# A selective-scan decoder layer: the sums over states as accumulating transposes

## The diff under test

A state is no longer added by one product with the identity. Its four 128 x 128 squares are each turned (`is_transpose`) and added into `ysum`, which so holds the transposed sum. After 16 states ScalarE copies `ysum` to SBUF (`copy_sums`), TensorE turns the four squares back into the same bank (`turn_sums`), and VectorE reads them out as before. The copy stands at the third step of the next block, the turn at the fourth, the read-out at the fifth. TensorE doesn't add states in steps 1 to 4 of a block; from step 5 on it adds two in a step until it has caught up at step 8 (`summed`). For the last block of a batch row the read-out moves from step 2 to 4 of the next row, the output projection from 3 to 5, the residual addition from 5 and 6 to 7, and the layer norm behind it by one step or two.

```diff
--- before.py
+++ after.py
@@ -67,8 +67,8 @@
 
 AT = {
 
-    "last_y": 2, "out_proj": (3, 3), "x1": (5, 6),
-    "ln_a_stat": 7, "ln_a_root": 7, "ln_a_norm": 8, "ln_a_turn": 7, "ln_a_copy": 11, "x_bias": 10,
+    "y_copy": 2, "y_turn": 3, "read_out": 4, "out_proj": (5, 5), "x1": (7, 7),
+    "ln_a_stat": 8, "ln_a_root": 8, "ln_a_norm": 9, "ln_a_turn": 9, "ln_a_copy": 11, "x_bias": 10,
     "query": 10, "row_const": 14, "query_copy": 15,
 
     "score": ((15, 16, 17, 18), (19, 20, 22, 23), (28, 29, 30, 31), (37, 38, 39, 40)),
@@ -182,8 +182,8 @@
         ip_mm, res_mm, res_ev, conv_step, silu_ok, b_mm, b_ev, res_ok, dt_mm, sp_step, pos_ok, dt_ok, dtx_ok, tap_ok = (
             sem(n) for n in ("ip_mm", "res_mm", "res_ev", "conv_step", "silu_ok", "b_mm", "b_ev", "res_ok", "dt_mm", "sp_step",
                              "pos_ok", "dt_ok", "dtx_ok", "tap_ok"))
-        da_ok, u_ok, scan_ok, sum_ok, y_ok, yg_ok, op_mm, x1_ok = (
-            sem(n) for n in ("da_ok", "u_ok", "scan_ok", "sum_ok", "y_ok", "yg_ok", "op_mm", "x1_ok"))
+        da_ok, u_ok, scan_ok, sum_ok, yT_ok, back_mm, y_ok, yg_ok, op_mm, x1_ok = (
+            sem(n) for n in ("da_ok", "u_ok", "scan_ok", "sum_ok", "yT_ok", "back_mm", "y_ok", "yg_ok", "op_mm", "x1_ok"))
 
         q_mm, q_ok, c_mm, c_ok, s_mm, fill_ok, inv_ok, pick_ok, max_ok, nmax_ok, exp_ok, rinv_ok = (
             sem(n) for n in ("q_mm", "q_ok", "c_mm", "c_ok", "s_mm", "fill_ok", "inv_ok", "pick_ok", "max_ok",
@@ -425,6 +425,11 @@
                     act.wait_ge(sp_step, n + 2)
                     nc.scalar.activation(e, e, ACT.Ln, bias=1.0).then_inc(sp_step, 1)
 
+                def copy_sums(b, j):
+
+                    act.wait_ge(sum_ok, b * STEPS + NST * (j + 1))
+                    nc.scalar.copy(dtx[:, j % 2, :], ysum[:]).then_inc(yT_ok, 1)
+
                 def silus(m):
                     act.wait_ge(conv_step, (TAPS - 1) * (m * KI + KI))
                     for j in range(KI):
@@ -449,9 +454,13 @@
                             wait(act, scan_ok, b * STEPS + i - DS + 1)
                             nc.scalar.activation(da[i % DS][:], dt_[:, j % 2, :], ACT.Exp,
                                                  scale=a_neg[:, j, n:n + 1]).then_inc(da_ok, 1)
+                            if j > 0 and n == when["y_copy"]:
+                                copy_sums(b, j - 1)
                             for k in range(1, KI):
                                 if i == when["softplus"][k]:
                                     softplus(b, k)
+                        if att_ and i == when["y_copy"]:
+                            copy_sums(a, KI - 1)
                         if inp:
                             if i == when["ln_m_root"]:
                                 ln_root(act, 0, m)
@@ -575,7 +584,7 @@
 
                 def read_out(b, j):
 
-                    dve.wait_ge(sum_ok, b * STEPS + NST * (j + 1))
+                    dve.wait_ge(back_mm, b * KI + j + 1)
                     nc.vector.scalar_tensor_tensor(out=dtx[:, j % 2, :], in0=of_row(xs, b, j), scalar=d_skip[:, j:j + 1],
                                                    in1=ysum[:], op0=ALU.mult, op1=ALU.add).then_inc(y_ok, 1)
                     dve.wait_ge(y_ok, b * KI + j + 1)
@@ -610,13 +619,13 @@
                             wait(dve, sum_ok, b * STEPS + i - HS + 1)
                             nc.vector.tensor_tensor_scan(h[:, i % HS, :], da[i % DS][:], u[:, i % 2, :], 0.0,
                                                          ALU.mult, ALU.add).then_inc(scan_ok, 1)
-                            if j > 0 and n == 2:
+                            if j > 0 and n == when["read_out"]:
                                 read_out(b, j - 1)
                             for k in range(1, KI):
                                 if i == when["dt_add"][k]:
                                     add_softplus(b, k)
                         if att_:
-                            if i == when["last_y"]:
+                            if i == when["read_out"]:
                                 read_out(a, KI - 1)
                             for t in range(T):
                                 if i == when["x1"][t // 2]:
@@ -732,8 +741,38 @@
                     if i % NST == 0:
                         wait(pe, y_ok, b * KI + i // NST)
                     pe.wait_ge(scan_ok, b * STEPS + i + 1)
-                    nc.tensor.matmul(ysum[:], ident[:], h[:, i % HS, :], start=i % NST == 0,
-                                     stop=i % NST == NST - 1).then_inc(sum_ok, 1)
+                    n = i % NST
+                    for t in range(T):
+                        last = nc.tensor.matmul(ysum[:, t * P:(t + 1) * P], h[:, i % HS, t * P:(t + 1) * P], ident[:],
+                                                is_transpose=True, start=n == 0 and t == 0, stop=n == NST - 1 and t == T - 1)
+                    last.then_inc(sum_ok, 1)
+
+                def turn_sums(b, j):
+
+                    pe.wait_ge(yT_ok, b * KI + j + 1)
+                    for t in range(T):
+                        last = nc.tensor.transpose(ysum[:, t * P:(t + 1) * P], dtx[:, j % 2, t * P:(t + 1) * P], ident[:])
+                    last.then_inc(back_mm, 1)
+
+                def summed(n):
+
+                    return max(0, min(2 * (n - AT["y_turn"] - 1), n))
+
+                def sum_states(b, i, scan, att_):
+
+                    when = AT
+                    j, n = divmod(i, NST)
+                    if n == 0:
+                        if j > 0 or att_:
+                            sum_state(b, i - 1)
+                    elif n == when["y_turn"]:
+                        if j > 0:
+                            turn_sums(b, j - 1)
+                        elif att_:
+                            turn_sums(b - 1, KI - 1)
+                    if scan:
+                        for k in range(summed(n - 1), summed(n)):
+                            sum_state(b, NST * j + k)
 
                 def mamba_in(b, i, scan, att_):
 
@@ -907,10 +946,8 @@
                 def body(b, scan, inp, att_):
                     when = AT
                     for i in range(STEPS):
-                        if att_ and i == 0:
-                            sum_state(b - 1, STEPS - 1)
-                        if scan and i >= 1:
-                            sum_state(b, i - 1)
+                        if scan or att_ and i < NST:
+                            sum_states(b, i, scan, att_)
                         if att_:
                             attention(b - 1, i, scan, inp)
                         if scan:
```

## The program it belongs to

```python
def step(h, inp):
    x_t, dt_t, B_t = inp
    dA = jnp.exp(dt_t[:, :, None] * A[None])
    h = dA * h + dt_t[:, :, None] * B_t[:, None, :] * x_t[:, :, None]
    y_t = h.sum(-1) + D[None, :] * x_t
    return (h, y_t)
...
y = _selective_scan(x_ssm, dt, A, B_C, D)
y = y * jax.nn.silu(res)
return y @ W_out.T
...
x = x + attn(layernorm(x))     # the scan
x = x + xattn(layernorm(x))    # cross attention
x = x + ffn(layernorm(x))      # routed feed-forward
```

## The kernel as it stood

| | |
|---|---|
| time, median of 3 (range) | 1221.5 us (1217.8 to 1224.59) |
| the profiled execution: its own time | 1217.78 us |
| the profiled execution: span | 1216.0 us |
| TensorE busy with matmuls | 1012.2 us, 83% |
| VectorE busy | 676.0 us, 56% |
| GpSimd busy | 592.2 us, 49% |
| ScalarE busy | 436.8 us, 36% |
| mean granted TensorE clock | 0.913 of full speed |
| state sums (line 735), TensorE | 512 matmuls (two for each of 256 sums), busy 282.9 us |

### Profiler output for the unedited kernel

One profiled execution on the slowest core, in us unless ns is written; L12 is line 12 of the kernel. 1 busy time (PEld: TensorE's weight loads), 2 busy tenths in 40 slices (PEclk: granted clock), 3 DMA queues, 4 the chain that ended last, 5 costly groups with the idle time before them and its releaser, 6 DMA issues. The chain is left out here.

```text
span 1216.0 us, 15047 instructions
## 1 busy us (share of the span) xinstructions
PE 1012.2 (83%) x4572; PEld 688.7 (57%) x4573; DVE 676.0 (56%) x1097; ACT 436.8 (36%) x811; POOL 592.2 (49%) x481
## 2 busy tenths in 40 slices
PE   5778777899887989987889997797379999999980
PEld 2333224455553535554445565576368989999980
DVE  4287567786446778545876576233653333343333
ACT  2544553353624325453344442032312222322220
POOL 2275565743544556434586453220088833544505
PEclk9889988899988889989889999799579999999995
DMA  9340021000016000004400004000465333311304
GB/s 325 141 157 0 1 87 53 0 14 1 1 68 209 2 7 7 1 1 145 134 0 14 1 1 139 1 14 16 144 221 134 106 106 106 108 41 35 104 27 138
DMA packets 48949, 85.36 MB, mean 70 GB/s; under 512 B 6292, under 2 KB 38696, under 8 KB 46856
## 3 DMA queue, kind: packets, MB, share of 16 engines
q1 hardware_dynamic: 43032, 65.77, 16.2%
q0 software_dynamic: 5872, 19.02, 5.3%
HBM read 65.64 MB, written 14.55 MB: 66 GB/s over the span
## 5 line engine op out<-in xcount | busy, mean ns | idle before, releaser
L373 POOL TENSOR_TENSOR u<-dtx,b_all 128x512 f32<-128x512 f32 x256 | 327.5, 1291 | 271.5 <-DVE h L611 268.6
L611 DVE TENSOR_TENSOR_SCAN h<-da,u 128x512 f32<-128x512 f32 x256 | 308.6, 1217 | 193.6 <-ACT da L450 128.8
L735 PE MATMUL ysum<-h,ident 128*128 128x512 f32 x512 | 282.9, 658 | 75.7 <-DVE dtx L579 44.0
L450 ACT ACTIVATE da<-dt_,a_neg 128x512 f32<-128x512 f32 x256 | 173.9, 688 | 126.3 <-DVE h L611 125.4
L735 PEld LDWEIGHTS ysum<-h,ident 128*128 128x128 f32 x512 | 97.8, 208 | 187.6 <-issue 63.4
L885 PEld LDWEIGHTS pv<-pT,ctx_n 128*128 128x128 f32 (+1 forms) x832 | 104.7, 198 | 24.9 <-issue 21.6
L885 PE MATMUL pv<-pT,ctx_n 128*128 128x128 f32 (+1 forms) x832 | 106.2, 282 | 1.5 <-DVE x_all L672 1.5
L856 PE MATMUL pa<-ctx_t,xnT_a 128*128 128x401 f32 (+1 forms) x256 | 98.7, 514 | 1.9 <-ACT xnT_a L496 1.4
L1330 DVE TENSOR_TENSOR hid<-act_,ps_u 128x352 f32<-128x352 f32 x78 | 40.5, 521 | 85.6 <-ACT act_ L1184 85.6
L1184 ACT ACTIVATE act_<-ps_g 128x352 f32<-128x352 f32 x78 | 36.3, 466 | 103.0 <-PE ps_u L1441 103.0
L1466 PE MATMUL ps_y<-w_hi,hidT_hi 128*128 x234 | 70.6, 302 | 2.7 <-DVE hidT_lo L1344 2.7
(11 more groups left out here) (213 smaller groups left out, 1703.9 us busy)
## 6 DMA issues: line engine op xcount, KB each, us to landing
b_all<-b_dram SPq DMA_DIRECT2D x16, 1024.0 KB, 4.6
ctx_t<-in_ctxT SPq DMA_DIRECT2D x4, 1601.0 KB
ctx_n<-in_ctx SPq DMA_DIRECT2D x4, 1536.0 KB
ffn_sorted<-yg SPq DMA_DIRECT2D x1, 4992.0 KB, 22.5
ffn_sorted<-y_sb SPq DMA_DIRECT2D x39, 128.0 KB, 1.7
tok_in<-tok SPq DMA_DIRECT2D x35, 128.0 KB
mask<-in_mask SPq DMA_DIRECT2D x16, 200.1 KB, 2.5
w_raw<-in_w1T SPq DMA_DIRECT2D x4, 704.0 KB, 4.4
```

What stands on the lines that cost most here:

```text
L373: nc.gpsimd.tensor_tensor(u[:, i % 2, :], dtx[:, j % 2, :], b_all[:, n, :], ALU.mult).then_inc(u_ok, 1)
L450: nc.scalar.activation(da[i % DS][:], dt_[:, j % 2, :], ACT.Exp, scale=a_neg[:, j, n:n + 1]).then_inc(da_ok, 1)
L611: nc.vector.tensor_tensor_scan(h[:, i % HS, :], da[i % DS][:], u[:, i % 2, :], 0.0, ALU.mult, ALU.add).then_inc(scan_ok, 1)
L735: nc.tensor.matmul(ysum[:], ident[:], h[:, i % HS, :], start=i % NST == 0, stop=i % NST == NST - 1).then_inc(sum_ok, 1)
```

## Timing with the edit

The kernel now needs 5.8% less time.

The changed kernel takes 1150.78 us (median of 4, 1147.45 to 1152.79) against 1222.64 us of the kernel before: a ratio of 0.9415, 95% interval 0.9379 to 0.9452. That is 72 us less; the two profiled executions lie 65 us apart. The forecast was 1150 us.

A forecast was written before the change was run, and what follows sets the result against it. The prediction took TensorE to bound the scans: 107 us of sums off and 7 us of turns added, a load about 100 us lower. About 70% of that would show: 1221.5 - 70, about 1150 us, range 1122 to 1182.

The forecast's parts named there:

- TensorE is the fullest engine, and its waiting work holds the others up: Scans, about 75 to 755 us: TensorE has 84 to 92 us of matmul per 100 us after 200 us; ScalarE and VectorE wait.
- A sum falls from 0.86 to 0.44 us: State sums on TensorE: four accumulating transposes cost what four plain ones do, which takes 107 us off over 256 sums.
- The strongest rival: State sums: an accumulating transpose costs two passes, so sums stay at 0.86 us; 1245 us in all, slower given 0.05.
- TensorE's load falls by 100 us and comes to that of VectorE: Scans: 107 us of sums removed, 7 us of turns added; TensorE's load falls about 15% of the stretch.
- 70% of the relief shows in the end: Whole kernel: engines stay coupled step by step, so about 70% of TensorE's relief shows in the end time, 70 us.
- The waits at block starts "should shrink a little": Row starts in the scans: TensorE's 44 us of waiting for VectorE's read-out shrink a little, as other work fills those steps.
- The relay of copy, turn and read-out: After each block's sums: 16 turns of 0.44 us, 7 us on TensorE, and 16 ScalarE copies of 0.5 us, mostly off the path.
- the way to the other side: The slower case, given 0.05: sums still take 0.86 us, turns and relay add 24 us, 1245 us in all.
- The expert stage is untouched: The expert stage: the change leaves it as it was.

## Afterwards

### Why the prediction's number was right, though some of its steps were wrong

The main cause of the measured 72 us is double, in two nearly equal parts. The new order alone made the kernel 39 us faster (1223.5 to 1184.1 us). The cheaper sum brought 42 us on top of it (1192.4 to 1150.8 us) and 36 us alone (1223.5 to 1187.3 us). The copy and the turn back cost 8 us (1184.1 to 1192.4 us). 39 - 8 + 42 is 73 us. The prediction put all of its 70 us on the cheaper sum with its copy and turns, which brought 34 us (42 - 8), and gave the new order next to nothing, which brought 39 us. Its number is right because one term was too large by about what another left out, and that is luck.

- **TensorE is the fullest engine, and its waiting work holds the others up: right.** It was busy 597.5 of 700 us in the stretch of the scans, VectorE 471.8 us, and ScalarE waited 8.8 us in one case for a projection that stood behind a stop of TensorE. The scans began at 55.7 us and not at about 75 us; nothing hangs on it.
- **A sum falls from 0.86 to 0.44 us: right.** Four accumulating transposes took 0.44 us, like four plain ones. The strongest rival, that accumulating costs two passes, is out.
- **So TensorE's load falls by 100 us and comes to that of VectorE: wrong in size.** With the order kept and only the form of the sum changed, the sums' busy time fell by 100 us (259.3 to 159.3 us), but TensorE's whole busy time in the scans only by 78 us (589.5 to 511.6 us), and VectorE's was 465.2 us. The rest of TensorE's work took 22 us longer, as the granted clock went from 0.93 to 0.88; 24 matmuls of one projection went from 602 to 889 ns each. (Records of neighbouring matmuls overlap, so 22 us is rough; added up by their own rows it is 19 us.) A price read at full clock didn't hold for the engine as a whole.
- **70% of the relief shows in the end: this step failed.** 42 of 107 us showed, 39%; in the old order 36 us, 34%. Beside the clock, TensorE's idle time rose by 42 us (78.5 to 120.4 us), of which 28 us are the sums' waits for the scans' results (16.8 to 44.5 us). The prediction did see that VectorE, 75% busy, can't be packed to 100%, but took 30% off for it where 60% was due. How far this goes was seen when half of 15 in 16 sums was left out: 57 us less of sums, 2 to 4 us less time.
- **The waits at block starts "should shrink a little": this step failed, and it made up for the one above.** The 44 us of TensorE waiting for the read-out were read as idle time of one engine. They stood ahead of projections that ScalarE waited for, for 8.8 us in one case, while VectorE waited for ScalarE. After 10 of the 15 stops TensorE also ran at the lower clock for a while. With the sums lagging behind the scans, and neither cheaper sums nor later steps, the wait was gone and the kernel took 1187.7 us, 33 us less than before. Its stretch of scans had 20 us less of TensorE's idle time and 17 us less of its busy time.
- **The relay of copy, turn and read-out: small, right.** The turns were priced at 7 us, and the relay cost 8 us; a copy on ScalarE took 0.58 us where 0.5 us had been estimated. The 24 us that the way to the other side gave it were too much.
- **The expert stage is untouched: right.** What follows the scans took 461 us before and 464 us after.

The granted clock in the scans was 0.92 before and 0.86 where only the form of the sum was changed. By the Trainium skill ("TensorE: Matmul & The Clock Gate", Part 4: PE-mode transpose) a transpose does not count as busy in the way that a matmul does when the clock is granted. That would agree with this fall. One place speaks for it: with the same work in the same order, eight matmuls of a projection took 3.68 us at a clock of 1.00 when the sums ahead of them were matmuls, and 5.38 us at a clock that fell to 0.50 when the sums were transposes, with only 1.1 us of idle time in the 7.4 us before; none stood there with the matmuls. But with half of the transposes left out the clock over the scans was lower still, 0.83, with more idle time, so an emptier engine seems to have a part in it. How much each makes stays open, and so does what of the end time the clock took by itself.

### What to carry to other kernels

Before pricing an operation on the fullest engine, look for the place where that engine's queue stops, and at what stands behind it. Moving the first sum behind ready work at the block starts, where TensorE had waited 15 times for 2.9 us on average, paid here nearly as much as halving the price of 256 sums (33 and 36 us, each alone). For relief on an engine that is coupled to others at every step, expect well under the whole, and less with each further step: here 39% of the first 107 us showed, and 2 to 4 us of the next 57. Where a change has several parts, a forecast needs a term for each; a right total doesn't show that the terms are.

### What the runs showed of the hardware that was not expected

- A float32 transpose that adds to what is in PSUM costs what a plain one costs. Both hold TensorE for 0.11 us (0.44 us for four), and the median record is 273 ns in the state sums and in the plain transposes before. The Trainium skill ("TensorE: Matmul & The Clock Gate", Part 4: PE-mode transpose) gives about 275 ns for one in a kernel, in bfloat16; the trace agrees for the median in float32. The same place says that the full clock does not engage for transposes, and there the measurement decides: twenty accumulating ones in a row took 2.35 us while the granted clock was 1.00.
- Every kernel with cheaper sums ran its scans at a lower granted clock than its counterpart with dear ones: 0.86 against 0.92 in the old order, 0.88 against 0.93 in the new one, and 0.83 with half of the squares left out. About a fifth of the busy time saved in the sums came back in TensorE's other work (22 of 100 us).
